# A banded attention and ternary feed-forward kernel on eight cores: engine orders written out call by call, 64-row band windows, and more tile buffers

**Trace summary.** How to read it: one execution, slowest core, us unless ns; L and a number is a source line. 1 busy time by engine, 2 the same in 40 slices (tenths; PEclk the granted TensorE clock), 3 DMA queues, 4 the chain that set the end, 5 groups by cost and what they waited for, 6 DMA issues and landing times.

```text
span 213.9 us, 4494 instructions; the slowest of 8 cores (211.6 to 213.9 us)
## 1 busy us (share of the span) xinstructions
PE 139.3 (65%) x1395; PEld 82.2 (38%) x1410; DVE 143.2 (67%) x229; ACT 124.0 (58%) x134; POOL 103.6 (48%) x161
## 2 busy tenths in 40 slices
PE   0012560016271563767699899899998999999982
PEld 0011210011220251544456556555655566666440
DVE  2143540092718769985989999998989979666722
ACT  0443500082547578476868769779687687776430
POOL 5151000142123520447668577596584676865670
PEclk9999999999999995899999999999999999999999
DMA  5999999546627161276666577799775544852234
GB/s 173 250 331 305 277 294 298 145 84 198 138 65 179 39 168 41 49 168 163 166 139 236 170 233 282 130 250 283 116 284 173 142 106 147 203 171 101 98 129 169
DMA packets 14248, 37.93 MB, mean 177 GB/s; under 512 B 2096, under 2 KB 4144, under 8 KB 13712
## 3 DMA queue, kind: packets, MB, share of 16 engines
q1 hardware_dynamic: 13072, 31.41, 52.1%
q10 hardware_dynamic: 1152, 6.23, 10.6%
HBM read 21.56 MB, written 12.01 MB: 157 GB/s over the span
## 4 chain that ended last, share of the span: by engine, by line
DVE 28%; PE 23%; DMA 18%; issue 13%; ACT 7%; POOLq 3%; POOL 3%; SPq 1%; ACTq 1%; DVEq 1%
PE ps_ff L583 11%; DMA alphab<-alpha 8%; DMA wlf<-wl 7%; PE ps_wp L528 6%; DVE xs L338 5%; DMA xs<-x 3%; DVE st L342 3%; DVE st L331 3%; DVE sums L364 3%; PE ps_bt L542 3%; DVE st L332 3%; DVE st L343 3%; DVE mx L352 3%; ACT wtern L501 2%; DVE wtern L414 2%
## 5 line engine op out<-in xcount | busy, mean ns | idle before, releaser
L583 PE MATMUL ps_ff<-wtern,xn2T 128*128 128x512 bf16 x241 | 56.9, 379 | 1.5 <-issue 0.7
L528 PE MATMUL ps_wp<-wlb,xnT 128*128 128x496 bf16 x128 | 39.0, 461 | 23.7 <-ACT xnT L438 23.7
L431 ACT ACTIVATE xn<-xs,nm,rs 128x1024 bf16<-128x1024 f32 x16 | 19.9, 1242 | 33.8 <-POOL nm L269 33.8
L453 ACT COPY bts<-ps_bt 128x1024 bf16<-128x1024 bf16 x32 | 30.6, 1006 | 14.3 <-PE ps_bt L542 14.3
L299 POOL TENSOR_TENSOR xs<-xs,biasb 128x1024 f32<-128x1024 f32 x16 | 37.8, 2363 | 0.0
L583 PEld LDWEIGHTS ps_ff<-wtern,xn2T 128*128 128x128 bf16 x256 | 23.5, 98 | 23.8 <-issue 0.6
L516 PE MATMUL ps_t<-ident,xn 128*128 128x128 bf16 x128 | 11.9, 248 | 29.7 <-ACT xn L431 29.2
L528 PEld LDWEIGHTS ps_wp<-wlb,xnT 128*128 128x128 bf16 x128 | 14.0, 113 | 43.4 <-issue 34.5
L373 DVE TENSOR_TENSOR xs<-ps_ff,xs 128x512 f32<-128x512 f32 x32 | 22.1, 691 | 12.3 <-PE ps_ff L583 9.2
L265 POOL TENSOR_SCALAR ve<-mv 128x1 f32<-128x1 f32 (+1 forms) x17 | 4.1, 239 | 49.9 <-DVE mv L334 29.3
L289 POOL TENSOR_TENSOR wn<-ex,recs 128x496 bf16<-128x496 f32 x16 | 19.8, 1237 | 8.0 <-DVE recs L368 8.0
(11 more groups left out here) (45 smaller groups left out, 207.6 us busy)
## 6 DMA issues: line engine op xcount, KB each, us to landing
xs<-x SPq DMA_DIRECT2D x16, 512.0 KB, 5.9
out<-xs SPq DMA_DIRECT2D x16, 512.0 KB, 5.0
bn<-stage SPq DMA_DIRECT2D x32, 192.0 KB, 4.2
xs<-wt ACTq DMA_DIRECT2D x4, 1024.0 KB, 25.9
xhs<-xn SPq DMA_DIRECT2D x31, 128.0 KB, 3.8
wlf<-wl ACTq DMA_DIRECT2D x4, 496.0 KB, 10.7
stage<-wn SPq DMA_DIRECT2D x16, 124.0 KB, 2.1
stage<-zero SPq DMA_DIRECT2D x1, 1548.0 KB, 36.4
```

Source lines behind the costliest of these rows:

```text
L431: scalar.activation(slot(xn, i, NX1, C), xs_t(i), ACT.Identity, bias=nm1[:, i + 1:i + 2], scale=rs1[:, i + 1:i + 2]).then_inc(s_n1, 1)
L453: scalar.copy(bts[:, o:o + 1024], ps_bt[g][:]).then_inc(s_ge, 1)
L528: mm = tensor.matmul(ps_wp[:, 0:F], xnT[:, o + cc * 128:o + (cc + 1) * 128], wlb[:, cc * F:(cc + 1) * F], start=(cc == 0), stop=(cc == NC8 ...
L583: mm = tensor.matmul(ps_ff[hf][:], xn2T[:, o + cc * 128:o + (cc + 1) * 128], wtern[:, cc * C + 512 * hf:cc * C + 512 * hf + 512], start=(c ...
```

**Old kernel.**

| what | us |
|---|---|
| median of 3 runs | 215.7 (215.04 to 215.85) |
| the profiled execution's own time | 215.48 |
| its span, slowest core (all cores 211.6 to 213.9) | 213.9 |

**Task.**

```python
def _L0_attn_ref(x, w_lin):
    w = jnp.einsum('btc,fc->btf', x, w_lin).reshape(B, T, H, K)      # H 16, K 31
    w = jax.nn.softmax(w.astype(jnp.float32), axis=-1).astype(x.dtype)
    ...
    we = jnp.where(mask, we, jnp.zeros((), dtype=we.dtype))          # band: s from t-30 to t
    xh = x.reshape(B, T, H, R).transpose(0, 2, 1, 3)
    out = jnp.einsum('bhts,bhsr->bhtr', we, xh)
    return out.transpose(0, 2, 1, 3).reshape(B, T, C)
...
def ternary_quantize(w):
    delta = THRESH_FACTOR * jnp.mean(jnp.abs(w))
    return jnp.where(w > delta, 1.0, jnp.where(w < -delta, -1.0, 0.0)).astype(w.dtype)
...
x = L0_attn_x                                                        # (4, 4096, 1024)
x = x + _L0_attn_ref(_layernorm(x, axis=-1), L0_attn_w_lin)
x = x + _L0_ffn_ref(_layernorm(x, axis=-1), L0_ffn_weight, L0_ffn_alpha, L0_ffn_bias)
```

**Patch.** The loops are replaced by one written list of calls for each engine; operations that stood in one call (statistics and their aggregate, maximum and subtraction, sums and reciprocals, the two halves of a band) are calls of their own. All loads are issued by SyncE, in a written order: the projection weights first, alpha behind them, the feed-forward weights between tiles. The band of a tile is read in four windows of 32 rows by 64 places, not two of 64 rows by 96, so that less is cleared in the stage, and the rest of each band buffer is zeroed once on GpSimd. Normalised tiles kept rise from 7 to 13, stage places from 3 to 4; band buffers fall from 4 to 3, transposed second-norm tiles from 4 to 3, and the two halves of a band share one PSUM buffer while the two kinds of tile transposes get one each. Projections may lead feed-forward by up to ten tiles.

```diff
-SROW = BROW + H
-BOFF = 34 * H
-BREAD = 32 * H
-NSTG = 3
-
-
-LB = 4
-LX = LB + 1
-L2 = LB + 2
-LF = LB + 3
-NI = NT + LF
-
-NX1 = 7
-NBN = 4
-NXT2 = 4
-XAHEAD = 3
+BWIN = 64 * H
+SROW = BWIN + H
+BOFF = 2 * H
+NSTG = 4
+
+NX1 = 13
+NBN = 3
+NXT2 = 3
+NSM = 4
+EPITCH = H
...
-    stage_d = nc.dram_tensor("stage", [NSTG * 128 * SROW], BF16, kind="Internal")
+    stage_d = nc.dram_tensor("stage", [NSTG * 128 * SROW + BOFF], BF16, kind="Internal")
...
-    zero = al("zero", [128, SROW // 2], BF16)
+    zero = al("zero", [128, SROW - F], BF16)
+    bn_at = (nc.sbuf_base + 31) // 32 * 32
     bn = al("bn", [128, NBN * BROW], BF16)
+    bnz = nc.alloc_sbuf_tensor_at("bnz", [128, NBN * BROW // 2], F32, offset=bn_at)
...
-    ps_t = nc.alloc_psum_tensor("ps_t", [128, C], BF16)
+    ps_t1 = nc.alloc_psum_tensor("ps_t1", [128, C], BF16)
+    ps_t2 = nc.alloc_psum_tensor("ps_t2", [128, C], BF16)
     ps_wp = nc.alloc_psum_tensor("ps_wp", [128, 512], F32)
-    ps_bt = [nc.alloc_psum_tensor(f"ps_bt{i}", [128, 1024], BF16) for i in range(2)]
...
+    ps_bt = nc.alloc_psum_tensor("ps_bt", [128, 1024], BF16)
...
+        def load_halo():
+            sync.dma_start(xh[32:64, :], halo_d[:]).then_inc(s_halo, 16)
...
+            if i >= NT - NC8:
+                sync.wait_ge(s_tern, i - (NT - NC8) + 1)
...
+        def load_wl(q):
+            sync.dma_start(wlf[:, 2 * q * F:2 * (q + 1) * F],
+                           wl_d[:, 2 * q * F:2 * (q + 1) * F]).then_inc(s_wl[q], 16)
...
+        def load_alpha():
+            sync.dma_start(alphab[:], bass.AP(alpha_d, 0, [[0, 128], [1, 1]])).then_inc(s_al_ld, 16)
...
+        def clear_stage():
+
+            sync.wait_ge(s_zb, 1)
+            sync.dma_start(bass.AP(stage_d, BOFF + F, [[NSTG * SROW, 128], [SROW, NSTG], [1, SROW - F]]),
+                           bass.AP(zero, 0, [[SROW - F, 128], [0, NSTG], [1, SROW - F]])).then_inc(s_zd, 16)
+            sync.dma_start(bass.AP(stage_d, 0, [[BOFF, 1], [1, BOFF]]), zero[0:1, 0:BOFF]).then_inc(s_zd, 16)
...
-                sync.wait_ge(s_rd[j % NBN], 32 * (j // NBN + 1))
+                sync.wait_ge(s_rd[j % NBN], 64 * (j // NBN + 1))
...
+            for j in range(4):
+                at = (i % NBN) * BROW + 32 * (j % 2 + 1) * H
+                sync.dma_start(bn[32 * j:32 * j + 32, at:at + BWIN],
+                               bass.AP(stage_d, ((i % NSTG) * 128 + 32 * j) * SROW,
+                                       [[BWIN, 32], [1, BWIN]])).then_inc(s_rd[i % NBN], 16)
...
-        half_shift(0)
-        for n in range(NI):
-            if n + 1 < NT:
-                half_shift(n + 1)
-            if n == 0:
-                sync.dma_start(biasb[:], bass.AP(bias_d, 0, [[0, 128], [1, C]])).then_inc(s_ba_ld, 16)
-                sync.dma_start(alphab[:], bass.AP(alpha_d, 0, [[0, 128], [1, 1]])).then_inc(s_al_ld, 16)
-            if 0 <= n - 1 < NT:
-                stage_write(n - 1)
-            if 0 <= n - 2 < NT:
-                stage_read(n - 2)
-            if n + XAHEAD < NT:
-                if n + XAHEAD == 8:
-                    sync.wait_ge(s_tern, NC8)
-                load_x(n + XAHEAD)
-            if 0 <= n - LF < NT:
-                store(n - LF)
...
+        load_halo(); load_wl(0); load_wl(1); load_wl(2); load_wl(3); load_alpha(); load_x(0); clear_stage()
+        load_x(1); load_wt(0); load_x(2); load_wt(1); half_shift(0); load_wt(2); half_shift(1); load_x(3)
+        load_wt(3); half_shift(2); stage_write(0); load_x(4); load_bias(); stage_write(1); half_shift(3)
+        stage_read(0); load_x(5); stage_write(2); stage_read(1); half_shift(4); stage_read(2); load_x(6)
+        stage_write(3); half_shift(5); load_x(7); stage_read(3); stage_write(4); half_shift(6); load_x(8)
+        stage_read(4); half_shift(7); load_x(9); stage_write(5); half_shift(8); stage_read(5); load_x(10)
+        stage_write(6); store(0); stage_read(6); half_shift(9); stage_write(7); load_x(11); store(1)
+        half_shift(10); stage_read(7); load_x(12); stage_write(8); half_shift(11); stage_read(8)
+        stage_write(9); store(2); load_x(13); stage_read(9); half_shift(12); store(3); stage_write(10)
+        load_x(14); stage_read(10); store(4); stage_write(11); half_shift(13); stage_read(11); load_x(15)
+        store(5); stage_write(12); half_shift(14); stage_read(12); store(6); half_shift(15); stage_write(13)
+        store(7); stage_read(13); stage_write(14); stage_read(14); store(8); stage_write(15); store(9)
+        stage_read(15); store(10); store(11); store(12); store(13); store(14); store(15)
...
-            if n == 0:
-                gpsimd.wait_ge(s_al_ld, 16)
...
+        def clear_bands():
+            gpsimd.memset(bnz[:], 0.0)
+            gpsimd.drain().then_inc(s_zb, 1)
+
+        def negate_alpha():
+            gpsimd.wait_ge(s_al_ld, 16)
+            gpsimd.tensor_scalar(nalpha[:], alphab[:], -1.0, None, ALU.mult)
+            gpsimd.drain()
+
+        clear_bands(); ln1(0); negate_alpha(); ln1(1); ln1(2); ln1(3); weights_mul(0); weights_mul(1)
+        ln1(4); weights_mul(2); ln1(5); ln1(6); weights_mul(3); ln1(7); weights_mul(4); ln1(8); ln2(0)
+        bias_add(0); weights_mul(5); ln1(9); ln2(1); ln2(2); weights_mul(6); bias_add(1); ln1(10)
+        bias_add(2); weights_mul(7); ln1(11); ln2(3); bias_add(3); weights_mul(8); ln1(12); weights_mul(9)
+        ln2(4); ln1(13); bias_add(4); ln2(5); weights_mul(10); bias_add(5); weights_mul(11); ln1(14); ln2(6)
+        bias_add(6); ln1(15); weights_mul(12); ln2(7); bias_add(7); ln1(16); ln2(8); weights_mul(13)
+        bias_add(8); ln2(9); weights_mul(14); ln2(10); bias_add(9); ln2(11); weights_mul(15); bias_add(10)
+        ln2(12); bias_add(11); bias_add(12); ln2(13); bias_add(13); ln2(14); bias_add(14); ln2(15)
+        bias_add(15)
...
+        def aggr1(k):
+            p = stats1_in(k)[0]
             vector.wait_ge(s_st, k + 1)
             vector.bn_aggr(mv1[p, 2 * k:2 * k + 2], st1[p, 12 * k:12 * k + 12]).then_inc(s_mv1, 1)
...
+        stats1(0); aggr1(0); cast(0); cast(2); cast(4); cast(6); stats1(1); aggr1(1); stats1(2); aggr1(2)
+        abs_sum(0); stats1(3); row_max(0); aggr1(3); less_max(0); row_sums(0); abs_sum(2); reciprocals(0)
+        row_max(1); less_max(1); abs_sum(4); row_sums(1); reciprocals(1); stats1(4); row_max(2); aggr1(4)
+        less_max(2); row_sums(2); abs_sum(6); reciprocals(2); abs_total(); delta(); stats1(5); ternary(0)
+        aggr1(5); ternary(1); row_max(3); ternary(2); less_max(3); stats1(6); row_sums(3); aggr1(6)
+        reciprocals(3); ternary(3); ternary(4); residual(0); row_max(4); ternary(5); less_max(4); stats1(7)
+        row_sums(4); aggr1(7); reciprocals(4); stats2(0); stats1(8); residual(1); aggr1(8); aggr2(0)
+        row_max(5); ternary(6); less_max(5); ternary(7); residual(2); row_sums(5); stats1(9); reciprocals(5)
+        aggr1(9); row_max(6); stats2(1); less_max(6); aggr2(1); out_half(0, 0); stats2(2); row_sums(6)
...
+        cast(1); cast(3); norm_halo(); cast(5); cast(7); norm1(0); evac_t1(0); norm1(1); abs_sum(1)
+        evac_t1(1); exps(0); norm1(2); abs_sum(3); evac_t1(2); exps(1); abs_sum(5); exps(2); norm1(3)
+        abs_sum(7); evac_t1(3); sign(0); sign(1); sign(2); sign(3); norm1(4); evac_band(0, 0); exps(3)
+        evac_t1(4); evac_band(0, 1); sign(4); norm1(5); sign(5); evac_t1(5); evac_band(1, 0); sign(6)
+        exps(4); evac_band(1, 1); sign(7); norm1(6); evac_band(2, 0); evac_t1(6); evac_band(2, 1); norm1(7)
+        exps(5); norm2(0); evac_t2(0); evac_t1(7); evac_band(3, 0); norm1(8); exps(6); evac_band(3, 1)
+        norm2(1); evac_t1(8); evac_t2(1); norm2(2); evac_band(4, 0); exps(7); norm1(9); evac_t2(2)
...
+        def band_transposes(i, g):
+            if g == 0:
+                tensor.wait_ge(s_rd[i % NBN], 64 * (i // NBN + 1))
+            if 2 * i + g >= 1:
+                tensor.wait_ge(s_ge, 2 * i + g)
...
+        transposes1(0); project(0); transposes1(1); project(1); transposes1(2); project(2); transposes1(3)
+        abs_across(); project(3); band_transposes(0, 0); transposes1(4); band_transposes(0, 1); project(4)
+        aggregate(0); band_transposes(1, 0); transposes1(5); band_transposes(1, 1); project(5); aggregate(1)
+        band_transposes(2, 0); transposes1(6); band_transposes(2, 1); aggregate(2); project(6)
+        transposes2(0); transposes1(7); band_transposes(3, 0); feed_forward(0, 0); feed_forward(0, 1)
+        band_transposes(3, 1); project(7); aggregate(3); transposes1(8); transposes2(1)
+        band_transposes(4, 0); feed_forward(1, 0); transposes2(2); band_transposes(4, 1); project(8)
+        transposes1(9); feed_forward(1, 1); aggregate(4); band_transposes(5, 0); project(9); transposes1(10)
+        transposes2(3); feed_forward(2, 0); band_transposes(5, 1); project(10); aggregate(5)
+        band_transposes(6, 0); feed_forward(2, 1); band_transposes(6, 1); transposes1(11)
```

(100 more changed lines are left out.)

174 lines of the change are left out of this document (81 added, 93 removed).

**Predicted.** The prediction took start waits, then TensorE, to bound the kernel: 62 us to the first residual, 106 work, 10 stalls and 6 ends make 184, with 1.6 about 186; it said 187 us, range 179 to 201.

**Effect.** Change in run time: -12.1%.

The kernel after takes 189.24 us (188.32 to 190.97) where the kernel before takes 215.71: a ratio of 0.8787, 95% interval 0.8721 to 0.8854.

The account below looks back on a forecast made before the run.

Parts of the forecast that it names:

- 16.55 us off the first residual: Before the steady stage: early alpha and a third of the bytes cleared move the first residual from 84.55 to 68 us.
- 6 more: Ahead of the first residual: signs and ternary weights out of whole rounds, aggregates and reciprocals apart, move it from 68 to about 62 us.
- 22.6 forecast: Start of the kernel: the first residual was to move from 84.55 to about 62 us in all.
- The wait that was taken whole: Start of the kernel: the chain's 16.55 us on the one-number load of alpha, claimed to come off in full.
- 106 us of TensorE's work: After the start: sixteen tiles 91 us, nine projections with transposes 20 us, less about 5 us for three band stages already done.
- 10 for stalls: After the start: an allowance of 10 us for stalls between in-order engines.
- 6 for the way from the first residual to the first feed-forward product and from the last product to the store: Both ends of TensorE's stretch: 6 us in all, from first residual to first feed-forward and from last product to store.
- the forecast span of 184 us: Whole kernel: 62, 106, 10 and 6 us make the span, about 186 us with the profiled execution's 1.6 us above it.
- The gain lies in the start and not in the lead: Ahead of the first feed-forward: some seven projections are done, as before, so the gain is in the start.
- TensorE and not VectorE sets the pace: After the start: the rest is TensorE's at 5.71 us a tile, where VectorE's residuals had followed 8.4 us apart.
- SyncE could issue everything: Load issue: SyncE issues every load and twice the band reads, named as a risk within the strongest way to slower.
- The strongest way to slower: Signs end at 84 us as before, engines stop each tile, VectorE's pace grows from 8.4 to 8.8 us: 220 us; slower 0.04.

**Why the prediction was right in the time, and where its steps failed.**

**The main cause.** The time fell from 215.71 to 189.24 us because the first residual, the first addition of a tile's attention output to its rows, comes 26 us earlier, at 58.4 and not 84.5 us; what follows it took 129.4 us before and 130.9 after. The largest part is that of the written lists of calls, taken with the buffers that changed along with them. Added to the loops one after another, the 64-place windows with their smaller clearing gave 0.9723 of the time before, the new load order on top 0.9641, and the written orders and buffers 0.8787: about 6, 2 and 18 us. With the two last steps in the other order, windows and written orders without the new loads gave 0.9206 and the loads then the rest: about 6, 11 and 9 us. So the written orders are worth 11 us with the old load order and 18 with the new one, and the new load order 2 us in the loops and 9 in the lists: some 7 us come only where both are there. With 7 normalised tiles and 3 stage places, as before, the ratio was 0.8778, so that these buffers carry nothing that shows.

**How the orders do it.** From the threshold of the ternary weights to the first residual the written orders take 14.3 us and the loops, with the same windows and loads, 26.2; with the old load order it is 14.6 and 25.9. That part, 11 to 12 us, comes with any load order. By the traces 7.6 us of it are ScalarE's: in the loops its first sign stands behind the exponentials of a tile not yet projected and begins 8.2 us after the threshold, in the lists 0.6 us after it; that was not tried by itself. The rest agrees with the run in which the eight signs and ternary steps were put back into one block: the stretch grew by 4.6 us, and the time from 0.8787 to 0.8915. Only with the new load order does the threshold come earlier too, at 44.1 and not 50.6 us, 6.5 us: the projection of tile 2 starts at 35.30 and not 40.57 us, since ScalarE copies its transposes ahead of other work, and the maximum and the last sums that follow it move along. With the old load order the threshold is at 52.3 us in loops and lists alike; there ScalarE has tile 2's statistics only late and normalises it at 37.6 us in the loops, at 39.0 in the lists.

**The start: 16.55 and 6 us were forecast, 7.7 and 18.4 measured.** The prediction took 16.55 us off the first residual for alpha issued early and a third of the bytes cleared, and 6 more for signs and ternary steps out of whole rounds. Both sizes were wrong, in opposite directions. Windows, small clearing, early alpha and new load order together moved the first residual in the loops by 7.7 us, from 84.5 to 76.8; the written orders and buffers moved it by 18.4 more, to 58.4. That the sum, 22.6 forecast and 26.1 measured, came near was luck.

**The wait that was taken whole.** With alpha issued early and nothing else changed the ratio was 0.9926 and the first residual did not move (84.8 us): the fourth tile of rows, issued behind bias into the same queues, landed at 47.06 us, and VectorE stood for it ahead of the sums of magnitudes. A chain names the wait that ended last; what its removal is worth is bounded by the next wait, and the trace of the kernel before had it: alpha let GpSimd go at 41.91 us, the fourth tile let VectorE go at 42.88:

```profile
41.91 0.23 POOL L265 TENSOR_SCALAR ve<-mv 128x1 f32<-128x1 f32 x1 [20.05 <-DMA alphab<-alpha]
```

```profile
42.88 0.69 DVE L331 BATCH_NORM_STATS2 st<-xs 128x6 f32<-128x512 f32 x1 [10.82 <-DMA xs<-x]
```

**The cleared bytes had no term of their own.** One megabyte of zeros put back ahead of the loads took the kernel after from 0.8787 to 0.918, 3.9 points. In the loops the windows and the smaller clearing gave 2.8 points with the old load order (1 to 0.9723) and 2.7 with the new one (0.9913 to 0.9641), so that there loads and bytes add up and neither hides the other.

**The rest was mis-sized by 8.9 us, and part of that was luck too.** Three terms were given for what follows the first residual: 106 us of TensorE's work, 10 for stalls, and 6 for the way from the first residual to the first feed-forward product and from the last product to the store. By the trace of the kernel after the first feed-forward product starts at 76.75 us and the last ends at 185.46. The busy times of the stretches are given as stretch, its us, busy us of PE, PEld, DVE, ACT and POOL, granted clock, DMA share and GB/s:

```profile
76.75 3.61 PE L620 MATMUL ps_ff<-wtern,xn2T 128*128 128x512 bf16 x16 [0.41 <-ACT xn2T L502]
```

```profile
58.42:76.75 18.33, 12.56 (x152) 8.49 (x152) 17.56 (x28) 15.22 (x17) 8.51 (x13) 0.81 0.59 170
76.75:185.46 108.71, 104.34 (x1128) 62.71 (x1128) 87.13 (x149) 79.77 (x83) 78.07 (x111) 1.00 0.51 162
```

Work and stalls, 116 us in the forecast, took 108.7. The 6 us took 22.2, 18.3 at the front and 3.8 at the end: VectorE was busy for 17.6 of those 18.3 us, with the last ternary steps, the statistics of further tiles and softmax steps. Against the forecast span of 184 us the start is 3.6 us short, the two ends 16.2 long, and work and stalls 7.3 short, which gives the 189.3 measured. The time was met because these errors cancel.

**What held.** The gain lies in the start and not in the lead: seven projections were done before the first feed-forward product in both kernels, nine were left, and 7 normalised tiles with 3 stage places ran as fast as 13 with 4. TensorE and not VectorE sets the pace behind the first feed-forward product, with 104.3 us of work recorded in 108.7. SyncE could issue everything: with the weights back on ScalarE and the old load order the kernel was slower, at 0.9206. The strongest way to slower, signs ending at 84 us as before, did not come: the last ternary step began at 70.8 us.

**Interleaving.** The Trainium skill, in Perfetto Trace Analysis, Optimization Strategy, holds that a kernel with several regimes may gain from interleaving them. Undoing the interleaving of the signs with the tiles' work cost the kernel after 1.3 points (the intervals just touch), which agrees; in the old loops, spreading the signs over four rounds gave 1.0031, so that it did not pay there.

**What stays open.** That about 130 us follow the first residual in all but one of the kernels, though VectorE set the pace there before and TensorE after, is measured and not explained. The lists of the five engines were not tried one by one, and not with the old windows. The band buffers, the transposed tiles and the PSUM buffers were not put back either; the second PSUM buffer for transposes serves work that needs the first residual, so by the program it can't have brought that forward. What of the 4.2 points that the old load order costs the kernel after is alpha's was not taken apart.

**What to carry to other kernels.**

Ahead of a steady stage, look for a moment from which the rest takes about the same time in most versions, here the first residual, and judge each part of a change by how far it moves that moment. Before taking a wait of the chain off, look for the next wait that ends behind it: here 16.55 us on a one-number load were worth 1.5 us, since another load had let its engine go only 1 us later. In a written list for each engine, what can start (a copy, a sign) should not stand behind what waits for another engine; the lists were worth 11 us with the old load order and 18 with the new one. Try two parts of a change in both orders before giving each its share: the load order was worth 2 us in the loops and 9 in the lists.

**What the runs showed of the hardware.**

Zeros written to DRAM ahead of loads in one queue were far dearer than their size. With 1 MB more of them the transfer engines were busy for all of 14 to 26 us (share 1.10) and moved 160 GB/s, against 324 without; at 324 GB/s the megabyte would be 3.2 us (an estimate from these rows), and the second tile of rows was met 9.4 us later. Where the full clearing of 1,548 KB ran in SyncE's queue while ScalarE's queue held the weights, in the kernel before, the same stretch moved 302 GB/s, against 134 with the same clearing and all loads in one queue:

```profile
14.00:26.00 12.00, 5.33 (x24) 2.67 (x24) 5.26 (x9) 5.67 (x9) 2.25 (x6) 1.00 1.01 302
```

The Trainium skill, in DMA: Bandwidth & Descriptors, Issuing engines are not separate DMA queues, says that transfers of all issuing engines share the same 16 engines and that several issuers save only issue time. In the rate of this stretch the traces do not agree. In the time they do not speak against it: most of the clearing taken away, with the shorter reads, moved the first residual by 6.3 us where the weights had a queue of their own (84.5 to 78.2) and by 6.4 where all loads were in one (83.2 to 76.8), so that no run here shows a second queue as a remedy. Why such writes are slow no run here shows.
